# A fused window-attention and expert block: phases of six and eight token rows behind attention, and another order of work in the turn

## What was changed

Strips stay as they are up to attention. Behind it the two strips of a pair are cut into a phase of 6 rows (3 tiles) and one of 8 rows (4 tiles), so that no tile is half empty. `oT`, the attention output, holds both strips. Loops run over two turns at a time, since the shapes alternate; every function behind attention takes `odd`. Loads of the residual and stores of the output follow the phases, with three transfers a strip on average for four. The order of work in `turn` is new on every engine. On PE the changes between the kinds of tiling of the array (whole; 64 columns wide; 32 rows deep) go from 15 a turn to 10, more products are issued in two halves of 64 columns, and on ACT the changes between the table of the exponential and that of the gelu go from four a turn to six.

```diff
+LOOP = 2
+PHASE = TP * (TILES - 1)
+def tiles(odd):
+    return TILES - 1 + odd % 2
...
-        oT = sb("oT", [128, CHUNKS, TOKENS])
+        oT = sb("oT", [128, CHUNKS, 2 * T + SLOT - SIDE])
...
-            with eng.Fori(1, STRIPS - DEPTH) as d:
-                turn(d)
+            with eng.Fori(LOOP, STRIPS - DEPTH, 2) as d:
+                turn(d, LOOP)
+                turn(d + 1, LOOP + 1)
...
-            def out_project(i):
+            def out_project(i, odd):
                 pe.wait_ge(oT_done, (i + 1) * PAIRS)
                 ps = take(i, "out")
-                for t in range(TILES):
+                for t in range(tiles(odd)):
                     for c in range(CHUNKS):
-                        for lanes, tokens in halves(t):
+                        for lanes, tokens in halves(t, PHASE * (odd % 2)):
...
-            def ffn_down(s, e):
+            def ffn_down(s, odd, e):
                 ps = take(s, f"down{e}")
                 pe.wait_ge(gelu_done, s * UP + (e + 1) * EC)
-                for t in range(TILES):
+                for t in range(tiles(odd)):
...
-                product(ps[:, 0:T], lambda h: w1_hl[h][:, n * 128:(n + 1) * 128],
-                        lambda h: tT[h][:, 0:T], parts).then_inc(up_filled, 1)
+                product(ps[:, 0:tiles(odd) * TP], lambda h: w1_hl[h][:, n * 128:(n + 1) * 128],
+                        lambda h: tT[h][:, 0:tiles(odd) * TP], parts).then_inc(up_filled, 1)
```

More of the change, by code:

```diff
@@ L248, in turns, with phase_tiles, moved, moved_before @@
         def turns(eng, turn):
-            for d in range(-DEPTH, 1):
-                turn(d)
-            with eng.Fori(1, STRIPS - DEPTH) as d:
-                turn(d)
+            for d in range(-DEPTH, LOOP):
+                turn(d, d % 2)
+            with eng.Fori(LOOP, STRIPS - DEPTH, 2) as d:
+                turn(d, LOOP)
+                turn(d + 1, LOOP + 1)
             for d in range(STRIPS - DEPTH, STRIPS):
-                turn(d)
+                turn(d, d % 2)
         def first(s):
             return isinstance(s, int) and s == 0
+        def phase_tiles(s, odd):
+            if isinstance(s, int):
+                return s // 2 * 7 + 3 + 4 * (odd % 2)
+            return (s >> 1) * 7 + 3 + 4 * (odd % 2)
+        def moved(s, odd):
+            return (s * 3 + 2 + odd % 2) * 16
+        def moved_before(s, odd):
+            return (s * 3 - odd % 2) * 16
         @block.sync
         def _(sp):
-            def rows(dram, i):
+            def strip_rows(i):
                 low = i * WS + SHIFT
@@ L271, in rows, with cut, strip_pieces, phase_pieces @@
                         skip_runtime_bounds_check_because="it is a row of image i >> 3")
[L272 to L279, removed]
+                return low, high
+            def cut(dram, first_row, count):
+                return dram[bass.ds(first_row, count), :, :].rearrange("r c e -> c r e")
+            def strip_pieces(tile, dram, i, odd):
+                low, high = strip_rows(i)
+                even_rows, odd_rows = tile[0:SIDE, :, :], tile[SLOT:SLOT + SIDE, :, :]
+                if odd % 2 == 0:
+                    a = cut(dram, low, WS)
+                    return (even_rows[:, 0:4, :], a[:, 0:7:2, :]), (odd_rows[:, 0:3, :], a[:, 1:6:2, :])
+                a, b = cut(dram, low, 4), cut(dram, high, 3)
+                return ((even_rows[:, 0:2, :], a[:, 0:4:2, :]), (odd_rows[:, 0:2, :], a[:, 1:4:2, :]),
+                        (even_rows[:, 2:4, :], b[:, 0:3:2, :]), (odd_rows[:, 2, :], b[:, 1, :]))
+            def phase_pieces(tile, dram, i, odd):
+                low, high = strip_rows(i)
+                even_rows, odd_rows = tile[0:SIDE, :, :], tile[SLOT:SLOT + SIDE, :, :]
+                if odd % 2 == 0:
+                    a = cut(dram, low, 6)
+                    return (even_rows[:, 0:3, :], a[:, 0:5:2, :]), (odd_rows[:, 0:3, :], a[:, 1:6:2, :])
+                a, b = cut(dram, low - 1, 5), cut(dram, high, 3)
+                return ((even_rows[:, 0:3, :], a[:, 0:5:2, :]), (odd_rows[:, 0:2, :], a[:, 1:4:2, :]),
+                        (even_rows[:, 3, :], b[:, 1, :]), (odd_rows[:, 2:4, :], b[:, 0:3:2, :]))
             def spread_values():
@@ L301, in _, with load_x @@
                     sp.dma_start(posr[at:at + WS, :].rearrange("p (r c) -> p r c", c=WS), near).then_inc(consts_in, 16)
-            def load_x(s):
-                a, b = rows(x, s)
+            def load_x(s, odd):
                 if first(s):
@@ L308, in load_x, with load_residual @@
                     sp.wait_ge(xhat_done, s)
-                move(pieces(x_in, a, b), x_loaded, True)
-            def load_residual(s):
-                a, b = rows(x, s)
+                move(strip_pieces(x_in, x, s, odd), x_loaded, True)
+            def load_residual(s, odd):
                 if first(s):
@@ L324, in value_blocks, with store, turn @@
                 spread_values()
-            def store(s):
-                a, b = rows(out, s)
+            def store(s, odd):
                 sp.wait_ge(acc_done, (s + 1) * E)
-                move(pieces(acc, a, b), stored, False)
-            def turn(d):
+                move(phase_pieces(acc, out, s, odd), stored, False)
+            def turn(d, odd):
                 if valid(d + 2):
                     value_blocks(d + 2)
-                    load_residual(d + 2)
+                    load_residual(d + 2, odd + 2)
                 if valid(d + 4):
-                    load_x(d + 4)
+                    load_x(d + 4, odd + 4)
                 if valid(d):
-                    store(d)
+                    store(d, odd)
             turns(sp, turn)
-            sp.wait_ge(stored, STRIPS * 4 * 16)
+            sp.wait_ge(stored, STRIPS * 3 * 16)
         @block.tensor
@@ L388, in first_norm, with second_norm @@
                 transpose_tiles(take(s, "T1"), xhat, rolls).then_inc(T1_filled, 1)
-            def second_norm(s):
+            def second_norm(s, odd):
                 pe.wait_ge(that_done, s + 1)
-                transpose_tiles(take(s, "T2"), that, flat).then_inc(T2_filled, 1)
+                ps = take(s, "T2")
+                for t in range(tiles(odd)):
+                    ins = nc.tensor.transpose(ps[0:C, t * TP:t * TP + LANES], that[:, t, :], flat[:, :])
+                ins.then_inc(T2_filled, 1)
             def keys(s, c, parts=1):
@@ L461, in out_project, with gate_scores @@
                 ins.then_inc(out_filled, 1)
-            def gate_scores(s):
+            def gate_scores(s, odd):
                 ps = take(s, "gate")
                 pe.wait_ge(tT_done, s + 1)
-                for t in range(TILES):
+                for t in range(tiles(odd)):
                     for a, b in ((0, 0), (0, 1), (1, 0)):
@@ L504, in _, with turn @@
             pe.wait_ge(bias_built, 1)
-            def turn(d):
-                if valid(d + 3):
-                    keys(d + 3, 0)
-                    keys(d + 3, 1)
-                    queries(d + 3, 2)
+            def turn(d, odd):
+                if valid(d + 2):
+                    scores(d + 2, 2)
+                if valid(d):
+                    ffn_up(d, odd, 8)
+                if valid(d + 2):
+                    turn_probs(d + 2, 0)
+                if valid(d + 3):
+                    first_norm(d + 3)
+                if valid(d):
+                    ffn_up(d, odd, 9)
+                if valid(d + 2):
+                    scores(d + 2, 3)
+                if valid(d + 1):
+                    out_project(d + 1, odd + 1)
+                if valid(d):
+                    ffn_up(d, odd, 10, 2)
+                    ffn_down(d, odd, 1)
+                    ffn_up(d, odd, 11, 2)
+                if valid(d + 3):
+                    keys(d + 3, 0, 2)
+                    values(d + 3, 0)
+                    queries(d + 3, 0, 2)
+                    queries(d + 3, 1, 2)
+                    keys(d + 3, 1, 2)
+                if valid(d):
+                    ffn_down(d, odd, 2)
+                if valid(d + 3):
@@ L511, in turn @@
                     keys(d + 3, 2)
                 if valid(d + 2):
-                    turn_probs(d + 2, 0)
                     turn_probs(d + 2, 1)
-                if valid(d):
-                    ffn_up(d, 4)
+                if valid(d + 3):
+                    queries(d + 3, 2)
+                if valid(d + 1):
+                    second_norm(d + 1, odd + 1)
+                if valid(d + 2):
+                    turn_probs(d + 2, 2)
+                    turn_probs(d + 2, 3)
                 if valid(d + 3):
@@ L518, in turn @@
                     scores(d + 3, 0)
+                    values(d + 3, 1)
+                if valid(d + 1):
+                    ffn_up(d + 1, odd + 1, 0, 2)
                 if valid(d):
-                    ffn_up(d, 5, 2)
+                    ffn_down(d, odd, 3)
                 if valid(d + 1):
[L522 to L525, removed]
+                    ffn_up(d + 1, odd + 1, 1, 2)
```

(171 more changed lines are left out.)

274 lines of the change are left out of this document (101 added, 173 removed), and 10 rows, old and new, of the table RING.

## What the kernel has to compute

```python
x = x + conv(_ln_c(x))                 # conv: shifted-window attention
t = x.reshape(B, H * W, C)
t = t + ffn(_ln_t(t))                  # ffn: four experts, the best two of each token

def conv(x):                           # windows of 7 x 7 tokens, 12 heads of 32
    x = roll(x, (-3, -3))
    q, k, v = split(x @ w_qkv.T, 3)    # then cut into windows
    dots = q @ k.T * scale + pos_emb + mask
    out = softmax(dots) @ v
    return roll(out @ w_out.T + b_out, (3, 3))

def ffn(x):
    probs = softmax(x @ gate_w + gate_b)
    masked = probs * top2_mask(probs); masked = masked / (masked.sum() + 1e-9)
    h = gelu(x @ w1[e] + b1[e])        # 96 -> 384, each e of 4
    y = h @ w2[e] + b2[e]              # 384 -> 96
    return sum(masked[e] * y[e])
```

## Baseline

| | before |
|---|---|
| time, median of 3 runs | 4165.8 us (4162.39 to 4167.24) |
| the profiled execution | 4165.57 us, span 4163.7 us |
| granted clock of TensorE, mean | 0.993 of full speed |
| busy: PE, DVE, ACT, POOL | 98%, 82%, 79%, 51% |
| PE, down products (L486), 128x96 f32 out | 24576 records, mean 246 ns |
| PE, out projection (L459), 128x96 f32 out | 6144 records, mean 246 ns |
| ACT, gelus (L686) | 853.6 us, idle before them 431.6 us |
| ACT, table loads (L686, L640) | 325.9 and 322.0 us |
| DMA | mean 63 GB/s |

### One profiled run, no edit

How to read it: one execution, slowest core, us unless ns; L and a number is a source line. 1 busy time by engine, 2 the same in 40 slices (tenths; PEclk the granted TensorE clock), 3 DMA queues, 4 the chain that set the end, 5 groups by cost and what they waited for, 6 DMA issues and landing times. The chain is left out here.

```text
span 4163.7 us, 216337 instructions
## 1 busy us (share of the span) xinstructions
PE 4093.7 (98%) x85892; PEld 3300.2 (79%) x85892; DVE 3406.9 (82%) x8870; ACT 3297.8 (79%) x6268; POOL 2123.4 (51%) x2446
## 2 busy tenths in 40 slices
PE   5999999999999999999999999999999999999998
PEld 3788888888888888888888888888888888888876
DVE  6888888888888888888888888888888888888884
ACT  3787888788788878888887888788788878888885
POOL 1455455555555555554555455455555555554554
PEclk8999999999999999999999999999999999999999
DMA  2233223322332332233233223322322332233231
GB/s 65 59 61 74 59 58 69 68 58 60 74 61 58 65 72 58 59 72 64 58 62 74 59 58 69 67 58 60 74 60 58 65 71 58 59 72 63 58 64 38
DMA packets 315779, 262.63 MB, mean 63 GB/s; under 512 B 183531, under 2 KB 315499, under 8 KB 315724
## 3 DMA queue, kind: packets, MB, share of 16 engines
q1 hardware_dynamic: 312824, 260.22, 31.0%
q10 hardware_dynamic: 2900, 1.61, 0.2%
HBM read 41.12 MB, written 19.27 MB: 15 GB/s over the span
## 5 line engine op out<-in xcount | busy, mean ns | idle before, releaser
L686 ACT ACTIVATE hT<-mm,drop 128x392 f32<-128x392 f32 x1536 | 853.6, 587 | 431.6 <-PE mm L367 409.4
L486 PE MATMUL mm<-w2s,hT 128*64 128x96 f32 x24576 | 1084.2, 246 | 0.9 <-ACT hT L686 0.9
L486 PEld LDWEIGHTS mm<-w2s,hT 128*64 128x64 f32 x24576 | 1050.0, 137 | 20.5 <-ACT hT L686 1.6
L1033 POOL TENSOR_TENSOR yb<-yb,b2s 128x384 f32<-128x384 f32 x512 | 547.6, 1070 | 500.6 <-ACT yb L607 500.6
L795 DVE SCALAR_TENSOR_TENSOR prob<-ps_s,score_scale,bias 128x588 f32<-128x588 f32 x512 | 421.8, 824 | 247.8 <-PE ps_s L424 220.6
L1007 POOL TENSOR_TENSOR ve<-mv,eps 128x4 f32<-128x4 f32 x256 | 51.6, 202 | 1102.6 <-DVE mv L773 1102.6
L1041 POOL TENSOR_TENSOR yb<-yb,gate 128x384 f32<-128x384 f32 x512 | 421.7, 834 | 356.8 <-DVE gate L905 356.8
L367 PE MATMUL mm<-tT_high,w_high 97*128 97x392 f16 (+1 forms) x1792 | 517.5, 337 | 5.7 <-ACT hT L686 2.8
L367 PE MATMUL mm<-tT_high,w_low 97*128 97x392 f16 (+1 forms) x1792 | 506.6, 329 | 0.0
L367 PE MATMUL mm<-tT_low,w_high 97*128 97x392 f16 (+1 forms) x1792 | 506.3, 329 | 0.0
L816 DVE TENSOR_TENSOR prob<-prob,rowinv 128x588 f32<-128x588 f32 x512 | 483.9, 945 | 17.7
(11 more groups left out here) (125 smaller groups left out, 7969.2 us busy)
## 6 DMA issues: line engine op xcount, KB each, us to landing
vd<-v SPq DMA_DIRECT2D x512, 384.0 KB, 5.6
x_in<-in_x SPq DMA_DIRECT2D x384, 42.0 KB
xr<-in_x SPq DMA_DIRECT2D x384, 42.0 KB
out<-acc SPq DMA_DIRECT2D x384, 42.0 KB
x_in<-in_x SPq DMA_DIRECT2D x128, 21.0 KB
xr<-in_x SPq DMA_DIRECT2D x128, 21.0 KB
out<-acc SPq DMA_DIRECT2D x128, 21.0 KB
w1s<-in_w ACTq DMA_DIRECT2D x1, 576.0 KB
```

Of the source, the lines that this page charges most:

```text
L486: ins = nc.tensor.matmul(ps[lanes, t * C:(t + 1) * C], hT[:, e * EC + j, tokens], w2s[:, e * EC + j, :], start=(j == 0), stop=(j == EC - 1))
L686: nc.scalar.activation(hT[:, n, 0:T], mm[bank(f"up{n}")][:, 0:T], ACT.Gelu, scale=drop[:, 1:2]).then_inc(gelu_done, 1)
L1033: nc.gpsimd.tensor_tensor(yb[e][:, :, :], yb[e][:, :, :], b2s[:, e:e + 1, :].broadcast_to([LANES, TILES, C]), ALU.add).then_inc(biased_don ...
```

## Forecast, written ahead of the run

The prediction took PE, busy 98% of the span, to bound the kernel: 4166 less 166 us (tiles) and 58 us (tiling changes) gives 3942 us; with some 20 us of waits for ACT it forecast 3965 us, range 3925 to 4060.

## Timing with the edit

Change in run time: +7.2%.

The changed kernel takes 4463.71 us (median of 4 runs, 4455.81 to 4489.88) against 4166.02 us: a ratio of 1.072, with a 95% interval of 1.068 to 1.076. It is 298 us slower; forecast were 201 us less.

What follows compares the result with a forecast made beforehand.

Steps and rivals of the forecast that it cites:

- length of a turn: One turn is one strip and lasts what PE streams: 4163.7 / 128 = 32.5 us.
- strongest way to a slower kernel: Exponentials and copies wait behind ACT's two new loads; PE waits 2.57 us a turn, 329 us in all: 4271 us.
- PE's waits: In the kernel before, PE's waits for the other engines are a few us in all.
- banks of PSUM: Only four banks to run ahead in, so ACT holds PE up in most turns, some 20 us in all.
- The tiles: Behind attention, 3.5 tiles on average for 4 take 1.3 us a turn off PE, 166 us in all.
- The tiling changes: On PE, 10 changes a turn for 15, about 0.09 us each, save 0.45 us a turn, 58 us in all.
- The table loads: On ACT, six a turn for four, 1.28 us each: ACT 92% busy, holding PE up some 20 us in all.
- PE alone: Time if only PE counts, after the savings of tiles and tiling changes: 4166 - 166 - 58 = 3942 us.

## Afterwards

### Why the prediction was wrong

**Main cause.** The change made the hardware loop two turns long. PE's code for two turns does not stay on the chip, and at each jump back (60 iterations) PE stands for 3 to 5 us for instructions and then works some microseconds at 1.2 GHz (in one such stretch the granted clock read 0.51, and the out projection took 3.87 us). The same changed kernel, with v in two buffers, takes 4421.3 us with the loop and 4086.0 us with all turns written out: 335 us. Doubling the loop body of the old kernel, and nothing else, took it from 4165.6 to 4761.5 us. The changed kernel fetched 12.68 MB of instructions, the old one 0.70 MB.

**The step that failed.** The prediction took the length of a turn for what PE's products stream and put the loop's new length at nothing: it has no term for it and no reason why. The runs showed 335 us in its place. No row of the old kernel's profile could show that price, as the body of one turn has no such wait, but the doubled body stood in the diff. The prediction's strongest way to a slower kernel, the two new table loads of ACT putting 329 us on PE's waits, is not what made it slower: with the same six loads a turn the kernel without a loop ran in 4086.0 us.

**Second cause.** ACT copies the projection v out of PSUM into one buffer, and a DMA lays it out for attention; the next copy may begin only when that transfer has landed. The new order asks for the buffer again 9.6 us after its last copy, while issue and transfer take 11.2 us; in the old order 23 us lay between. With all turns written out, a second buffer for v took the kernel from 4283.5 to 4086.0 us, 198 us. With the loop it was 4463.7 to 4421.3 us, 42 us: there ACT waits for the transfer in about every second turn only (68 times, 110.2 us, against 127 times, 244.1 us), as the stall at the jump gives it time in the other. The prediction named banks of PSUM and table loads as what might hold PE up, not this circle through a DMA. The measured loss is the sum: 335 us for the loop and 42 us for v, less the 80 us by which the kernel without both is faster than before, make 297 us.

**The tiles: right in kind.** Forecast were 1.3 us of PE a turn from 3.5 tiles for 4. The down product of three tiles takes 1.49 us, that of four 1.98 to 2.0. A turn takes 31.71 us with the new order and 7-row strips, and 31.30 us with phases, no loop and two buffers for v, in which PE still waits 85 us / 128 = 0.67 us for copies of v. An estimate from these is 31.71 - (31.30 - 0.67) = 1.1 us.

**The tiling changes: wrong in size.** Forecast were 58 us from five fewer changes of 0.09 us a turn. The new order alone took 4166.3 us for 4165.6; over two turns projections and up products became 0.92 us shorter, but transposes and attention 0.79 us longer, and why was not isolated. The Trainium skill, "TensorEngine Tiling (Array Packing)", section "Key Properties", says that changing the tiling mode drains the engine. The single step of 0.26 us for 0.17 agrees with that, but the count of changes times 0.09 us did not give the time of a turn.

**The table loads: right in kind.** Six a turn did not bound the kernel: the new order alone has ACT at 86% and costs nothing. Some 85 us of waits for a copy of v behind a load are left in the kernel without a loop, where "some 20 us, more if it goes badly" was forecast.

**The length of a turn and PE's waits.** The prediction divided the whole span by 128 strips and got 32.5 us. A turn in the middle of the old kernel takes 31.75 us; the rest of the span lies at its start and end. PE's waits, put at a few us in all, add up to 59 us, but all of them lie in the first 200 us and behind 4000 us. The forecast time does not rest on either.

**The sum.** Without the loop and with two buffers for v the changed kernel takes 4085.96 us, 144 us above the 3942 us worked out for PE alone: 85 us of waits for copies of v, some 50 us of tiling changes that did not pay, and a rest that was not traced.

### What to carry to other kernels

Before a loop body is lengthened (here because two shapes alternate), ask whether its code still stays on the chip. Two rows of the profile tell it together: the instruction queue's packets (43 or 774 here) and PE's waits for "issue" behind the jump. Packets alone do not tell it, as the kernel without a loop moved 678 and had no such wait. If the body does not fit, write the turns out, or keep it at one turn. Fewer, longer iterations helped here (4464 us with 60 iterations, 4401 with 30), but with the body of four turns ACT stalled at the jump too. When an order is tightened, follow each buffer that a DMA reads from its last write to its next one, and set issue plus landing time against that distance.

### What was unexpected of the hardware

- 0.7 MB of instructions served 121 iterations of one turn, 12 to 13 MB were fetched once the body had two turns. Written out, 11.11 MB streamed through the same queue without one stall at the scores. The price sits in the jump, not in the amount.
- The price of a jump differed: 5.6 us an iteration in the changed kernel, with one stall of about 3 us, 9.9 us in the old kernel with a doubled body, with two stalls, of 2.81 and 3.84 us in the iteration shown. What sets it was not isolated.
- Which engines stall changes with the body. With two turns only PE did (186.6 to 213.4 us in the changed kernel); with four turns ACT too waited 126.9 us in 29 times and DVE 44.0 us in 34, and a second instruction queue moved 310 packets for 17.
- After gaps of 3 us in PE's work the clock read 0.51, some microseconds after the work had begun again; the 48 records of the out projection then took 3.87 us. In the old kernel with the doubled body the clock read 0.50 for some 13 us.
